# Second attention of a fused two-layer tower: score maxima as biases of eight exponentials instead of matmuls, and the first norm moved to VectorE

### What is the reference?

```python
h = weight[x]                                             # [128, 128, 256]
h = h + attn(layernorm(h), Wq, bq, Wk, bk, Wv, bv, Wo, bo)  # causal, window 64, 16 heads of 64
# second block, z = layernorm(h):
q, k, v = split_heads(z @ Wq), split_heads(z @ Wk), split_heads(z @ Wv)
scores = einsum('bqd,bkd->bkq', q, k) / sqrt(256)
attn = softmax(scores, axis=-1)                           # over q, for each k
z = einsum('bkq,bkv->bqv', attn, v)                       # heads joined
z = l2_normalize(l2_normalize(z @ Wo) @ Wff)
out = h + gelu(z)
```

### What was edited?

Four things change. (1) The second attention's maxima are no longer added on TensorE; VectorE scales them to float32 biases (`bias2`), and ScalarE computes `exp(SCALE2 * scores + bias)` in eight instructions of 128 columns, one for each head. For even `v` two stand behind the taking of q, four behind that of o, and two behind the first jobs of the next step; for odd `v` they stand behind q, v and o of the same step. (2) VectorE handles z before the maxima instead of behind them. (3) The first layer norm is applied by VectorE with the mean subtracted, instead of by ScalarE with a shift from GpSimd. (4) The splitting of weights during the first two iterations is spread over other steps, the output projection's weights in four parts.

```diff
--- before.py
+++ after.py
@@ -75,7 +75,7 @@
         return [(d + shift, n) for d, n in at(kind, (s - 1) % STEPS, [d - shift for d in live])]
 
 
-    SETUP = {(-1, 3): 1, (-1, 5): 2, (0, 1): 3, (0, 2): 4, (0, 3): 5, (0, 4): 6}
+    SETUP = {(-1, 3): "wv", (0, 0): 0, (0, 1): 1, (0, 2): 2, (0, 3): 3, (0, 4): 4, (0, 5): 5, (0, 6): 6, (0, 7): "wo2", (1, 0): "wf"}
 
     def live_in(it):
         return [d for d in SPAN if 0 <= it - d < NG]
@@ -168,7 +168,8 @@
         qk2 = sb("qk2", [P, 2 * (H * HALF + DH2)], F16)
         qk2T = sb("qk2T", [P, 2, 2, H // 2, P], F16)
         v2 = sb("v2", [P, 2, D], F32)
-        neg_max2 = sb("neg_max2", [P, 2, 2, 4], BF16)
+        neg_max2 = sb("neg_max2", [P, 8], F32)
+        bias2 = sb("bias2", [P, 8], F32)
         f = sb("f", [P, 2, 2, 8, P], F32)
         sum2 = sb("sum2", [P, 2, H], F32)
         rsum2 = sb("rsum2", [P, 2, H], F32)
...
@@ -427,11 +427,6 @@
 
                         pool.wait_ge(ln1_eps, count(it, 1, -1, 1))
                         nc.gpsimd.tensor_tensor(rstd[:, 0, :], rstd[:, 0, :], pow_half[:], ALU.pow).then_inc(ln1_rs, 1)
-                        pool.wait_ge(ln1_rs, count(it, 1, -1, 1))
-                        for t in range(T):
-                            sh = nc.gpsimd.tensor_scalar(shift[:, 0, t:t + 1], mv[:, 0, t, 0:1], rstd[:, 0, t:t + 1],
-                                                         -1.0, ALU.mult, ALU.mult)
-                        sh.then_inc(ln1_sh, 1)
                     for d, t in at("res1", s, live):
                         pool.wait_ge(gathered2, count(it, 16 * T, d, 16 * T))
                         pool.sem_inc(pool_past, 1)
...
@@ -559,36 +556,29 @@
                                              accum_out=ss[:, e, n:n + 1]).then_inc(ss_ok, 1)
                     nc.scalar.activation(z2[:, n], b[:, D:2 * D], ACT.Copy).then_inc(done[kind], 1)
 
-            def exp2(it, d, v):
+            def exp2(it, d, v, some):
 
                 t, c = v // 2, v % 2
-                act.wait_ge(s2_less, count(it, W, d, v + 1))
+                act.wait_ge(m2_ok, count(it, W, d, v + 1))
                 ge(act, made["z"], count(it, T, d, t - 1))
-                nc.scalar.activation(f[:, t % 2, c].rearrange("p (b m) n -> p b (m n)", b=2), EF[:], ACT.Exp,
-                                     scale=SCALE2).then_inc(f_exp, 2)
-
-            def normed(it, d, t):
-
-                act.wait_ge(ln1_sh, count(it, 1, d, 1))
-                ge(act, made["xT"], count(it, T // 2, d, 0))
-                nc.scalar.activation(xn[:, t], rows[:, t], ACT.Identity, scale=rstd[:, 0, t:t + 1],
-                                     bias=shift[:, 0, t:t + 1]).then_inc(xn_ok, 1)
+                for h in some:
+                    ins = nc.scalar.activation(f[:, t % 2, c, h], EF[:, h // 4, h % 4 * P:(h % 4 + 1) * P], ACT.Exp,
+                                               scale=SCALE2, bias=bias2[:, h:h + 1])
+                ins.then_inc(f_exp, 1)
 
             def iteration(it, live):
                 for s in range(STEPS):
-                    for d, v in before(s, live, "s2"):
-                        exp2(it, d, v)
                     for kind, d, n in jobs(s, live, 0):
                         if kind != "wo":
                             taken(it, kind, d, n)
+                    for d, v in before(s, live, "s2"):
+                        if v % 2 == 0:
+                            exp2(it, d, v, range(6, 8))
                     for d, t in before(s, live, "wo"):
                         act.wait_ge(ln2_sh, count(it, T, d, t + 1))
                         ge(act, made["x2T"], count(it, T, d, t - 1))
                         nc.scalar.activation(x2[:, t % 2], h2[:, (it - d) % 2, t], ACT.Identity, scale=rstd[:, 1, t:t + 1],
                                              bias=shift[:, 1, t:t + 1]).then_inc(x2_ok, 1)
-                    if s == 2 and -1 in live:
-                        normed(it, -1, 0)
-                        normed(it, -1, 1)
                     if s == 4 and 2 in live:
                         act.wait_ge(nrm, count(it, 7, 2, 7))
                         act.wait_ge(done["wf"], count(it, T, 2, T))
@@ -601,16 +591,23 @@
                         ge(act, e_l, count(it, W, d, w - 1))
                         nc.scalar.activation(e_f[:, w % 2].rearrange("p b c n -> p b (c n)"), AB[:], ACT.Exp,
                                              scale=SCALE1).then_inc(e_exp, 1)
+
+                    places = {"q": (range(0, 2), range(0, 2)), "v": (None, range(2, 4)), "o": (range(2, 6), range(4, 8))}
+                    kinds = [kind for kind, _, _ in jobs(s, live, 1)]
                     for kind, d, n in jobs(s, live, 1):
                         if kind != "pv":
                             taken(it, kind, d, n)
-                    if s == 2 and -1 in live:
-                        normed(it, -1, 2)
-                        normed(it, -1, 3)
+                        for dd, v in at("s2", s, live):
+                            if kind in places and places[kind][v % 2]:
+                                exp2(it, dd, v, places[kind][v % 2])
+                    for kind in places:
+                        for d, v in at("s2", s, live):
+                            if kind not in kinds and places[kind][v % 2]:
+                                exp2(it, d, v, places[kind][v % 2])
                     if (it, s) in SETUP:
                         highs(SETUP[it, s])
 
-            highs(0)
+            highs("front")
             iterations(nc.scalar, iteration)
...
@@ -720,9 +719,17 @@
                 dve.wait_ge(ln1_mv, count(it, T, -1, T))
                 nc.vector.tensor_scalar(rstd[:, 0], mv[:, 0, :, 1], LN_EPS, None, ALU.add).then_inc(ln1_eps, 1)
 
+            def normed(it):
+
+                dve.wait_ge(ln1_rs, count(it, 1, -1, 1))
+                ge(dve, made["xT"], count(it, T // 2, -1, 0))
+                for t in range(T):
+                    nc.vector.tensor_scalar(xn[:, t], rows[:, t], mv[:, 0, t, 0:1], rstd[:, 0, t:t + 1], ALU.subtract,
+                                            ALU.mult).then_inc(xn_ok, 1)
+
             def sums(it, d, v):
                 t, c = v // 2, v % 2
-                dve.wait_ge(f_exp, count(it, 2 * W, d, 2 * v + 2))
+                dve.wait_ge(f_exp, count(it, 3 * W, d, 3 * v + 3))
                 nc.vector.tensor_reduce(out=sum2[:, t % 2, c * 8:(c + 1) * 8], in_=f[:, t % 2, c], op=ALU.add,
                                         axis=AX.X).then_inc(f_sum, 1)
                 if c == 0:
@@ -750,6 +757,8 @@
                     for kind, d, n in jobs(s, live, 0):
                         if kind in ("x2T", "qk2", "k", "xT"):
                             rest(it, kind, d, n)
+                    if (it - (s == 0), (s - 1) % STEPS) in SETUP and (it, s) != (-1, 4):
+                        lows(SETUP[it - (s == 0), (s - 1) % STEPS])
                     for d, v in before(s, live, "s2"):
                         sums(it, d, v)
                     for kind, d, n in jobs(s, live, 0):
@@ -757,18 +766,26 @@
                             rest(it, kind, d, n)
                     if s == 1 and -1 in live:
                         first_norm(it)
+                    for kind, d, n in jobs(s, live, 1):
+                        if kind == "z":
+                            rest(it, kind, d, n)
                     for d, v in at("s2", s, live):
                         dve.wait_ge(s2_ps, count(it, W, d, v + 1))
-                        ge(dve, s2_less, count(it, W, d, v - 1))
-                        nc.vector.tensor_reduce(out=neg_max2[:, v % 2], in_=EF[:].rearrange("p b (c n) -> p b c n", c=4),
-                                                op=ALU.max, axis=AX.X, negate=True).then_inc(m2_ok, 1)
+                        nc.vector.tensor_reduce(out=neg_max2[:].rearrange("p (b c) -> p b c", b=2),
+                                                in_=EF[:].rearrange("p b (c n) -> p b c n", c=4),
+                                                op=ALU.max, axis=AX.X, negate=True).then_inc(m2_raw, 1)
+                        dve.wait_ge(m2_raw, count(it, W, d, v + 1))
+                        ge(dve, f_exp, count(it, 3 * W, d, 3 * v))
+                        nc.vector.tensor_scalar(bias2[:], neg_max2[:], SCALE2, None, ALU.mult).then_inc(m2_ok, 1)
                     for kind, d, n in jobs(s, live, 1):
-                        if kind != "v2":
+                        if kind not in ("v2", "z"):
                             rest(it, kind, d, n)
-                    if (it, s) in SETUP:
-                        lows(SETUP[it, s])
-
-            lows(0)
+                    if s == 2 and -1 in live:
+                        normed(it)
+                    if SETUP.get((it, s)) == "wv":
+                        lows("wv")
+
+            lows("front")
             iterations(nc.vector, iteration)
...
@@ -944,21 +961,14 @@
                     pe.wait_ge(qk2_in[t % 2], 16 * (2 * (it - d) + t // 2 + 1))
```

(44 more changed lines are left out.)

### What does the profiler show before the change?

How to read it: one execution, slowest core, us unless ns; L and a number is a source line. 1 busy time by engine, 2 the same in 40 slices (tenths; PEclk the granted TensorE clock), 3 DMA queues, 4 the chain that set the end, 5 groups by cost and what they waited for, 6 DMA issues and landing times. The chain is left out here.

```text
span 2994.6 us, 90539 instructions
## 1 busy us (share of the span) xinstructions
PE 2910.2 (97%) x37583; PEld 1879.7 (63%) x37583; DVE 2337.0 (78%) x3946; ACT 1815.4 (61%) x3341; POOL 1952.5 (65%) x2137
## 2 busy tenths in 40 slices
PE   7999999999999999999999999999999999999985
PEld 3666666666666666666666666666666666666652
DVE  4678888878887878888778888778888878887774
ACT  4456665666665666666666665666665666665653
POOL 4666666666666666666666666666666666666661
PEclk9999999999999999999999999999999999999997
DMA  2012112222212222112222212221212221222211
GB/s 89 22 37 44 37 37 51 44 44 44 37 37 51 44 44 43 38 37 51 44 44 36 45 37 46 49 44 32 49 37 44 51 44 30 51 37 44 44 41 39
DMA packets 308314, 128.92 MB, mean 43 GB/s; under 512 B 280233, under 2 KB 298946, under 8 KB 307906
## 3 DMA queue, kind: packets, MB, share of 16 engines
q1 hardware_dynamic: 295618, 89.56, 16.3%
q0 software_dynamic: 12288, 33.57, 5.3%
HBM read 39.20 MB, written 16.78 MB: 19 GB/s over the span
## 5 line engine op out<-in xcount | busy, mean ns | idle before, releaser
L412 POOL TENSOR_TENSOR e_lo<-e_f,e_hi 128x1024 f16<-128x1024 f32 x256 | 545.8, 2132 | 21.9
L602 ACT ACTIVATE e_f<-scores 128x1024 f32<-128x1024 f32 x256 | 262.8, 1026 | 292.9 <-PE scores L921 270.0
L785 PE MATMUL ring<-xT_hi,w_hi 128*128 128x512 f16 x1024 | 388.6, 380 | 6.1 <-DVE k_lo L669 3.7
L533 ACT ACTIVATE q_hi<-ring,bias_qk 128x512 f16<-128x512 f32 x256 | 175.9, 687 | 352.7 <-PE ring L785 352.7
L785 PE MATMUL ring<-xT_lo,w_hi 128*128 128x512 f16 x1024 | 388.7, 380 | 0.0
L785 PE MATMUL ring<-xT_hi,w_lo 128*128 128x512 f16 x1024 | 388.6, 380 | 0.0
L398 POOL TENSOR_SCALAR_AFFINE_SELECT e_f<-e_f 128x1024 f32<-128x1024 f32 x256 | 281.3, 1099 | 149.7 <-ACT e_f L602 149.2
L763 DVE TENSOR_REDUCE neg_max<-scores 128x8 bf16<-128x1024 f32 x256 | 312.5, 1221 | 2.7 <-PE scores L951 1.9
L726 DVE TENSOR_REDUCE sum<-f 128x8 f32<-128x1024 f32 x256 | 309.5, 1209 | 4.8 <-ACT f L567 4.8
L669 DVE SCALAR_TENSOR_TENSOR q_lo<-ring,bias_qk,q_hi 128x512 f16<-128x512 f32 x256 | 191.9, 750 | 152.5 <-ACT q_hi L533 150.1
L748 DVE TENSOR_REDUCE neg_max<-scores 128x8 bf16<-128x1024 f32 x256 | 310.9, 1214 | 0.0
(11 more groups left out here) (152 smaller groups left out, 8596.1 us busy)
## 6 DMA issues: line engine op xcount, KB each, us to landing
out_dram<-y SPq DMA_DIRECT2D x32, 512.0 KB, 4.3
rows<-in_L_tok_weight_dram,idx POOLq DMA_INDIRECT x128
res<-in_L_tok_weight_dram,idx POOLq DMA_INDIRECT x128
qk2T<-qk SPq DMA_TRANSPOSE x128, 4.6
idx<-in_x_dram SPq DMA_DIRECT2D x64, 2.0 KB, 3.5
f<-in_L_attn_Wk_dram SPq DMA_DIRECT2D x1, 1024.0 KB, 5.3
f<-in_L_attn_Wq_dram SPq DMA_DIRECT2D x1, 1024.0 KB, 6.5
qk2T<-in_L_attn_Wo_dram SPq DMA_DIRECT2D x1, 1024.0 KB, 9.4
```

Source lines behind the costliest of these rows:

```text
L412: nc.gpsimd.tensor_tensor(e_lo[:, w % 2].rearrange("p b c n -> p (b c n)"), e_f[:, w % 2].rearrange("p b c n -> p (b c n)"), e_hi[:, w % 2 ...
L533: nc.scalar.activation(hi[:, n], b, ACT.Identity, bias=bias_qk[:, w, n:n + 1]).then_inc(high[kind], 1)
L602: nc.scalar.activation(e_f[:, w % 2].rearrange("p b c n -> p b (c n)"), AB[:], ACT.Exp, scale=SCALE1).then_inc(e_exp, 1)
L785: ins = MM(dst, x, w, start=n == 0, stop=n == 3 * len(a) - 1, skip_group_check=True)
```

### How fast was the old version?

| | |
|---|---|
| time, median of 3 runs | 2996.6 us (2995.9 to 2998.1) |
| profiled execution, its own time | 2996.4 us |
| profiled span | 2994.6 us |
| TensorE busy | 2910.2 us, 97% |
| VectorE busy | 2337.0 us, 78% |
| ScalarE busy | 1815.4 us, 61% |
| GpSimd busy | 1952.5 us, 65% |
| granted TensorE clock, mean | 0.992 of full speed |

### What did the forecast say?

The prediction took TensorE, busy for 97% of the span, as the bound. 2996.6 us - 112 (matmuls) + 115 (scores2 wait) + 32 (step 4) gave about 3030; it predicted 3028 us, range 2975 to 3065.

### Faster or slower?

The kernel now needs 5.0% more time.

The changed kernel takes 3146.2 us (median of 4 runs, 3145.5 to 3148.7) against 2996.3 us: 1.050 of the time before, 95% interval 1.049 to 1.052. It is 150 us slower; the prediction was 3028 us.

The account below looks back on a forecast made before the run.

Parts of the forecast that it names:

- the norm's move: First layer norm applied by VectorE instead of ScalarE: claimed neutral, with no term in the sum.
- the saving: TensorE's two 512-column matmuls (line 959) removed in each of 256 steps: 0.44 us a step, 112 us in all.
- ScalarE's and VectorE's other extra work: ScalarE's longer work otherwise falls into its idle time; even steps other than step 4 come out about even.
- The wait of scores2: TensorE's scores2 waits for the last two exponentials in 128 odd steps: 0.8 to 1.0 us each, 100 to 128 us.
- The price of a short exponential: One 128-column exponential on ScalarE: estimated 0.27 us, plus 0.09 for the bias operand.
- Step 4: Maxima and biases now between z and o_f on VectorE: TensorE waits about 1 us in 32 steps, 32 us.
- Other even steps come out about even: VectorE taking z before the score maxima costs about nothing in even steps other than step 4.
- The prediction had put one at 0.25 us: Computing the biases on VectorE between z and o_f in step 4: an estimated 0.25 us, beside 1.2 us of maxima.

### Why the prediction had the direction and missed the size

**The main cause.** The change took 150 us (2996.3 to 3146.2 us) because it put the last two of eight exponentials of every second half sequence behind the next step's first jobs. ScalarE works in order, so they follow the squares of wf, which follow the last wf matmul, and TensorE's next scores, which need the same PSUM tile, wait for them in each odd step. With that pair alone moved back into its own step the kernel took 3007.9 us: 138 us of the 150 went. In the kernel before, its single 1024-column exponential moved to that same place cost 226 us by itself. So the place is the cause, not the number of the instructions. The prediction had this wait and forecast a slower kernel for it; what failed are steps around it: it followed the late pair to TensorE alone, took the norm's move as neutral, put the saving too high, and took ScalarE's and VectorE's other extra work as hidden.

**The saving, put at 112 us: mechanism right, size too large.** The two matmuls give back 0.43 to 0.46 us wherever nothing else is in the way (11.06 to 10.60 us from step 3 to 4). But with only these matmuls left out the kernel took 2913.9 us, 83 us less and not 112: in steps 2 and 3 VectorE's values v2n (the scaled v of the second attention) and qk2 were then late, and the interval from step 2 to 3 grew from 12.10 to 12.33 us instead of shrinking by 0.44. The prediction took an engine that is busy for 97% of the span as one that nobody else could hold up.

**The wait of scores2, put at 0.8 to 1.0 us, 115 us in all: right, and slightly too small.** The trace shows TensorE idle for 0.83 us before it. By the starts of scores2 the loss is 1.1 us: the interval from step 6 to 7 went from 11.13 to 11.81 us, where 10.7 would have been had the gain stood (0.68 + 0.43). Four of these are 4.4 us a group, 141 us; 1.0 us of each came back when the pair alone was moved. The idle figure is smaller than the lost time: in the kernel before, scores2 starts 0.05 us after the start of the matmul ahead of it, in the changed kernel 1.05 us after it, but that matmul is shown for 0.22 us and only the rest counts as idle. The price of a short exponential was right: estimated at 0.27 + 0.09 = 0.36 us, measured 0.378. The Trainium skill, page "ScalarE: Activation LUTs", section "What ACT_TABLE_LOAD costs", puts an ACTIVATE with a per-partition bias at about 280 ns + 0.833 ns a column, which is an estimate of 387 ns for 128 columns; it also says that each such operand adds about 93 ns and that neighbours overlap by as much. The trace agrees, with 378 ns for one and 0.64 us for a pair, so about 0.12 us of overlap.

**What was overlooked: the sum on VectorE waits for the same pair.** The prediction followed the late exponentials only to TensorE. VectorE's sum waited for them too, 1.49 us idle in each odd step, and in step 1 the first norm's statistics and the maxima stand between this sum and o_f. TensorE waited 1.53 us there for o_f; the interval from step 1 to 2 grew by 0.86 us where it should have shrunk by 0.43, so 1.3 us in each of 32 groups, 41 us, had no term in the sum. About half of it (0.59 us) returned with the pair moved back. Another 0.51 us returned with the norm back on ScalarE, where the scaling of the biases took 0.17 us in step 1 instead of 0.68, since it no longer ran beside an addition of GpSimd.

**"The norm's move is neutral": wrong.** Four instructions of 0.5 us on VectorE in step 2 stand ahead of the maxima and the low part of qk2, and the wf matmul waits 1.0 us for the bank. The interval from step 2 to 3 grew by 1.77 us; 0.7 of that is the net loss of any odd step, 1.1 us had no term, 34 us in all. Not all of it is the norm's: with the norm back on ScalarE this interval shortened by 0.49 us, and 0.67 us are lost in it as well with nothing changed but the two matmuls left out (12.33 us where 11.66 would have been). With the norm back the kernel took 3124.6 us, 22 us less than the changed one; the steady part gained 32 us, half of it in the interval from step 1 to 2 as said, and a slower fill took some back.

**Step 4, put at 1 us a group, 32 us in all: right in the trace, smaller in effect.** TensorE idled 0.90 us for o_f there, and with z behind the maxima the interval from step 4 to 5 shortened by 1.1 us. But the whole gained only 11 us (3135.6 us), since the low part of z then came late in steps 6 and 0, where the scaling of the biases took 0.9 us instead of 0.17. "Other even steps come out about even" held only with the order as changed.

The two terms that the sum did not have, 41 + 34 us, and the scores2 wait's 26 us beyond its 115 make 101 us of the 118 us between 3028 and 3146; the saving's shortfall between steps 2 and 3 lies within the 34. Between steps 7 and 0, 0.23 us were saved instead of 0.44, another 7 us. The rest was not followed up.

**The waits do not add up.** A forecast from adding the traced waits failed in an experiment as well: with the pair, the order and the norm all undone, about 2885 us were expected and 3002.6 us came out. There ScalarE's extra time shows itself, which the prediction took as falling into idle time: it runs without a gap from the exponentials over the norm to qk2, and TensorE waited 28 us for qk2. It waited 36 us for z, behind scalings of 0.91 to 0.94 us in three steps of a group. So maxima by biases do not pay in any of the placements tried here, though TensorE is rid of work that is worth 83 us. How much of the last 89 us (3002.6 against 2913.9) is the eight instructions and how much the bias computation was not separated by a run. Nor was the new spreading of the weights' splitting run by itself; what remained of the loss lies in the steady steps (90.2 us a group against 87.6), where no weights are split. Nor was it tried what the scaling would cost in a place where no instruction of GpSimd runs.

### What carries over to other kernels?

When work moves within an engine's in-order program, follow the result to every reader, not only to the engine that bounds: here the tile had two, TensorE (wait for the buffer) and VectorE (the sum), and the second delay came out at TensorE again a step later. Don't put the release of a single buffer behind an instruction that waits for the bounding engine's latest output: then the wait is in the chain at every turn. And when an engine is busy for 97%, price a saving on it by one run with only that work left out, and price a set of waits together: each removed wait uncovers the next. Where a small VectorE instruction is added to a tight chain, look at what GpSimd runs beside it: here one took 0.17 us alone and up to 1.49 us beside GpSimd.

### What did the runs show of the hardware?

In the changed kernel the scaling of eight biases by VectorE (128x8) took 0.17 to 0.22 us in 158 of 256 cases and 0.42 to 1.49 us in the other 98. Each of the 98 ended together (within 0.04 us) with an instruction of GpSimd. GpSimd's masking in the changed kernel ends at 1500.70, VectorE's scaling, started while it ran, ends at 1500.72, and one that starts with no instruction of GpSimd running takes 0.17 us:

```profile
1499.61 1.09 POOL L398 TENSOR_SCALAR_AFFINE_SELECT e_f<-e_f 128x1024 f32<-128x1024 f32 x1 [0.46 <-ACT e_f L592]
...
1500.22 0.50 DVE L779 TENSOR_SCALAR bias<-neg_max 128x8 f32<-128x8 f32 x1
...
1535.05 0.17 DVE L779 TENSOR_SCALAR bias<-neg_max 128x8 f32<-128x8 f32 x1
```

The Trainium skill, page "SBUF — State Buffer", section "SBUF: two separate sides", says that the port pair shared by GpSimd and VectorE is an exclusive lock between a GpSimd instruction and a VectorE instruction in a 2-port mode: whoever starts first has it for the whole instruction. The trace agrees for GpSimd's masks and additions; it does not show the mode. It disagrees for the small pow: 31 scalings started while line 457 was shown as running and took 0.17 us each, as if alone (spans on GpSimd are rough, though). All in all the scalings took 84.6 us instead of 44 (256 times 0.17), and in step 1, where VectorE has no slack, they stood between the maxima and o_f for 0.68 us. The prediction had put one at 0.25 us, for step 4, where it took 0.22. With z behind the maxima, 187 of the 256 took over 0.25 us; with pair, order and norm all undone, 94.
